# Folding two masked score blocks inside their PSUM bank, and a row minimum over 128 columns

**Profiler page.** The page is one execution under the profiler, slowest core; times in us unless marked ns, Lnnn a source line. Parts: engine busy times, 40 slices in busy tenths (PEclk is TensorE's granted clock), DMA queues, the critical chain, the costliest instruction groups (busy, mean ns, idle before and its releaser), DMA issues.

```text
span 738.4 us, 13821 instructions
## 1 busy us (share of the span) xinstructions
PE 718.1 (97%) x3692; PEld 604.5 (82%) x3692; DVE 573.5 (78%) x1932; ACT 412.7 (56%) x1122; POOL 394.5 (53%) x466
## 2 busy tenths in 40 slices
PE   8899789999999999999999999999999999998998
PEld 6688567888888888888888888888888888887786
DVE  6898867877787877777787777777777787788795
ACT  3324376656765576557655766576656665654320
POOL 0674358634964477438653765368535853462420
PEclk9999999999999999999999999999999999999999
DMA  8140003100220022002100120003000300020002
GB/s 278 54 169 15 1 1 99 44 1 1 73 71 1 0 71 64 7 0 71 57 14 0 57 71 14 0 30 98 14 0 0 104 24 1 0 115 1 1 29 86
DMA packets 25842, 32.12 MB, mean 44 GB/s; under 512 B 5833, under 2 KB 14281, under 8 KB 25298
## 3 DMA queue, kind: packets, MB, share of 16 engines
q1 hardware_dynamic: 25232, 30.69, 13.0%
q10 hardware_dynamic: 578, 1.05, 0.4%
HBM read 27.54 MB, written 4.19 MB: 43 GB/s over the span
## 4 chain that ended last, share of the span: by engine, by line
PE 83%; DVE 10%; issue 2%; POOL 2%; ACT 2%; DMA 1%; SPq 0%; DVEq 0%; POOLq 0%
PE bank L1102 32%; PE bank L1160 22%; PE bank L1145 8%; PE bank L1124 6%; PE bank L1068 5%; PE bank L1132 3%; PE bank L1121 2%; PE bank L1085 1%; POOL wo_lo L360 1%; DVE stats L674 1%; PE bank L1122 1%; PE bank L1111 1%; DVE swap L689 1%; PE bank L1053 1%; DVE xnT_lo L696 1%
## 5 line engine op out<-in xcount | busy, mean ns | idle before, releaser
L368 POOL TENSOR_TENSOR swap<-swap,rope 128x512 f32<-128x512 f32 x80 | 104.4, 1305 | 130.0 <-ACT swap L523 130.0
L549 ACT ACTIVATE bank<-sm,nmax 128x128 f32<-128x128 f32 x128 | 47.6, 372 | 144.7 <-DVE prob L813 143.6
L375 POOL TENSOR_SCALAR_AFFINE_SELECT pT_hi_lo<-pT_hi_lo 128x256 fp32r<-128x256 f32 x128 | 52.4, 410 | 135.3 <-DVE pT_hi_lo L828 135.2
L523 ACT ACTIVATE swap<-bank 64x512 f32<-64x512 f32 x160 | 95.0, 594 | 11.2 <-PE bank L1102 6.8
L557 ACT ACTIVATE pT_hi_lo<-bank 128x256 fp32r<-128x256 f32 x128 | 49.0, 383 | 77.6 <-PE bank L1132 55.2
L385 POOL TENSOR_TENSOR q_lo<-rot,q_hi 128x512 fp32r<-128x512 f32 x64 | 82.9, 1295 | 7.5 <-ACT q_hi L531 7.5
L828 DVE TENSOR_TENSOR pT_hi_lo<-bank,pT_hi_lo 128x256 fp32r<-128x256 f32 x128 | 53.8, 420 | 36.9 <-ACT pT_hi_lo L557 34.7
L1160 PE MATMUL bank<-wo_hi,oT_hi 128*128 128x512 f32 x256 | 74.6, 413 | 0.3 <-DVE x L841 0.3
L1102 PE MATMUL bank<-xnT_hi,wq_hi 128*128 128x512 f32 x256 | 71.5, 391 | 2.1 <-DVE v_lo L797 1.4
L1102 PE MATMUL bank<-xnT_lo,wq_hi 128*128 128x512 f32 x256 | 73.4, 390 | 0.0
L1102 PE MATMUL bank<-xnT_hi,wq_lo 128*128 128x512 f32 x256 | 72.3, 395 | 0.0
(11 more groups left out here) (150 smaller groups left out, 1745.7 us busy)
## 6 DMA issues: line engine op xcount, KB each, us to landing
raw<-in_L_attn_wq SPq DMA_DIRECT2D x32, 256.0 KB, 3.0
raw<-in_L_attn_wo SPq DMA_DIRECT2D x32, 256.0 KB, 2.7
x<-in_L_attn_x SPq DMA_DIRECT2D x4, 512.0 KB, 7.3
raw<-in_L_attn_wk SPq DMA_DIRECT2D x8, 256.0 KB, 2.6
raw<-in_L_attn_wv SPq DMA_DIRECT2D x8, 256.0 KB, 2.6
out<-x SPq DMA_DIRECT2D x8, 256.0 KB, 2.0
raw<-in_L_ffn_W_base ACTq DMA_DIRECT2D x4, 256.0 KB, 5.2
wb_keep_hi<-q_hi SPq DMA_DIRECT2D x1, 1024.0 KB, 4.8
```

The costliest lines, as they stand in the source:

```text
L368: nc.gpsimd.tensor_tensor(w, w, tab, ALU.mult).then_inc(t2_done, 1)
L375: nc.gpsimd.affine_select(pT_both[:, :, 2, h, :], pT_both[:, :, 1, h, :].bitcast(F32), pattern=[[0, 2], [1, P]], compare_op=ALU.is_ge, fil ...
L523: last = nc.scalar.activation(swap[a:a + half, m % 2, :], A[m % 2][b:b + half, :], ACT.Copy)
```

**Timings so far.**

| | before |
|---|---|
| median of 3 runs | 740.03 us (739.24 to 740.05) |
| the profiled execution | 740.12 us, span 738.4 us |
| TensorE matmul busy | 718.1 us (97%) |
| VectorE busy | 573.5 us (78%) |
| ScalarE busy | 412.7 us (56%) |
| GpSimd busy | 394.5 us (53%) |
| mean granted TensorE clock | 0.995 of full speed |
| share of the chain that ended last | TensorE 83%, VectorE 10% |

**Reference program.**

```python
q = (x @ wq).reshape(B, S, N_Q_HEADS, HEAD_DIM)
k = (x @ wk).reshape(B, S, N_KV_HEADS, HEAD_DIM)
v = (x @ wv).reshape(B, S, N_KV_HEADS, HEAD_DIM)
q, k = _rope(q, pos), _rope(k, pos)
qg = q.reshape(B, S, N_KV_HEADS, G, HEAD_DIM)
scores = jnp.einsum('bqhgd,bshd->bhgqs', qg, k) * sm_scale
allowed = (j <= i) & (j > i - 128)
scores = jnp.where(allowed, scores, neg)
attn = jax.nn.softmax(scores, axis=-1)
out = jnp.einsum('bhgqs,bshd->bqhgd', attn, v).reshape(B, S, 32 * 128)
return out @ wo
```

**Change tried.** The fused add of the mask with a minimum over 256 columns, and the pairwise reduction that then folds 256 columns to 128, are replaced. A predicated copy overwrites the older key block in the bank with the newer one wherever the mask is not zero, and a plain reduction takes the minimum over the 128 columns that result, into nmax. The second exponential reads the folded block from the bank and no longer from prob. The first row block's add (L805) and fused minimum (L810) and the small memset stay.

```diff
@@ softmax_exp @@
                 for i, (lo, hi) in enumerate(((0, P), (P, 2 * P))):
-                    src = prob[:, s % 2, 2 * P:3 * P] if i else sm[:, s % 2, 0:P]
+                    src = S[s % 2][:, 2 * P:3 * P] if i else sm[:, s % 2, 0:P]
@@ softmax_min @@
                 nc.vector.tensor_tensor(sm[:, s % 2, 0:P], sc[:, P:2 * P], mask[:, 0:P], ALU.add).then_inc(part_done, 1)
-                nc.vector.tensor_tensor_reduce(sm[:, s % 2, P:3 * P], sc[:, 2 * P:4 * P], mask[:, P:3 * P],
-                                               1.0, FMAX, ALU.add, ALU.min, nmax[:, s % 2, 1:2]).then_inc(part_done, 1)
+                nc.vector.copy_predicated(sc[:, 2 * P:3 * P], mask[:, P:2 * P].bitcast(I32), sc[:, 3 * P:4 * P]).then_inc(part_done, 1)
                 dve.wait_ge(part_done, 2 * u + 2)
                 nc.vector.memset(gate[:, :], 0.0)
                 nc.vector.tensor_tensor_reduce(sm[:, s % 2, 0:P], sc[:, 0:P], sm[:, s % 2, 0:P], 1.0, FMAX,
                                                ALU.add, ALU.min, nmax[:, s % 2, 0:1])
-
-                nc.vector.tensor_reduce(prob[:, s % 2, 2 * P:3 * P], sm[:, s % 2, P:3 * P].rearrange("p (a n) -> p n a", a=2),
+                nc.vector.tensor_reduce(nmax[:, s % 2, 1:2], sc[:, 2 * P:3 * P],
                                         axis=mybir.AxisListType.X, op=ALU.min).then_inc(min_done, 1)
```

**After the run.** About level: a run takes 0.43% less time than it did.

The kernel became faster: 736.12 us (median of 6 runs, 735.94 to 737.06) against 739.63 us for the kernel before (6 runs, 738.85 to 740.07). The ratio is 0.9957, with a 95% interval from 0.9947 to 0.9968, so 0.3 to 0.5%. The forecast was 738.1 us, with a range that ended at 736.9 us, above the measured time.

The account below looks back on a forecast made before the run. TensorE was taken to bound the kernel almost everywhere. Gains of 1.4 us in the last half group and 0.6 us in the start-up, together 2.0 us, took 740.03 to 738.1 us; range 736.9 to 739.8 us.

Parts of the forecast that it names:

- Where the change can pay: Only where TensorE idles: 4.3 us of the attention's 24 us start-up, 2.8 us from 655 to 680 us.
- The fall of that busy time: Over the kernel, VectorE's busy time falls by some 35 to 45 us, nearly all of it to no effect.
- The length of one minimum: In each unit, the softmax minimum on VectorE gets 0.23 us shorter, taken between 0.14 and about 0.28 us.
- The exponential's input: In each unit's exponential, the input moves from SBUF to PSUM; nothing was counted for it.
- The last half group: From 653 to 675 us the chain passes through six minima, 0.23 us shorter each: 1.4 us gained.
- The start of the attention: In the start-up, two or three shortened minima are on the chain: 0.6 us gained.
- The strongest way to a slower end: In-bank copy takes about 0.9 us; eight or nine chain minima bring 3 us, 743 us; slower by over 0.2%: chance 0.07.

**Why the prediction was wrong, and where it was right.**

The main cause of the measured outcome is that each softmax minimum became 0.28 us shorter on VectorE, which shortened the kernel in the few units in which TensorE waits for VectorE. With the change in the first 16 units alone 1.90 us went between the attention's first minimum and the start of its last half group; with it in the last 15 alone 1.11 us went from there to the end; and with it in the 97 in between nothing went (ratio 0.9998, 0.9989 to 1.0007). The whole change gave 1.83 and 1.11 us in the same two places. A reduction of 0.20 us put back into each unit took back 1.12 and 0.78 us of them.

Where the change can pay. The prediction said that only the start of the attention and the last half group can gain, since TensorE is busy for all of the 520 us from 135 to 655 us. Right: the run with the middle units alone shows it, with VectorE's busy time 25 us lower and the time unmoved. The fall of that busy time with the whole change was forecast at 35 to 45 us; it was 33.6 us, a little less.

The length of one minimum. It was put at 0.23 us shorter, between 0.14 and 0.28 us, in case the predicated copy should be dearer than an add of the same width. The copy took 285 ns and the add 279 ns, and the chain's minimum went from 1.23 to 0.95 us, so the upper end was true. The cautious middle cost 0.05 us per unit.

The exponential's input. It was counted as nothing. Reading the bank in place of SBUF took 32 ns off that exponential (352 to 320 ns), and from one early unit's minimum to the next one's the chain shrank by 0.315 us (17.11 to 15.85 us over four units), not by 0.28 us. This part was read from the two traces and was not tried by itself.

The last half group. Forecast were six minima of 0.23 us, 1.4 us; it was 1.11 us. Six minima of 0.28 us would have made 1.7 us. That much wasn't there, because the chain changed hands. Before, VectorE, with its releasers, held the chain from 653 to 675 us. The first and the last of the six minima there:

```profile
654.71 0.20 DVE sm L805
...
673.22 0.20 DVE sm L805
```

The chain of the kernel after, in that stretch:

```profile
658.20 0.23 PE bank L1130 x2
...
659.89 0.20 DVE sm L805
660.09 0.20 DVE bank L806
...
663.10 0.36 PE bank L1119
...
668.88 2.99 PE bank L1158 x12
```

Now TensorE holds it up to 658.4 us and again from 663.1 us, and one minimum is left on it. TensorE's waits there fell from 2.7 to 1.3 us. The count of minima on the old chain was an upper bound here, since TensorE took the chain over once most of its own waits were gone.

The start of the attention: the step that failed. It said "in the start-up two or three are on it: 0.6 us". Five were on it, one behind the other, and the stretch gained 1.83 us. The kernel before has this chain of waits, of which only the starts of the minima are shown:

```profile
87.48 0.20 DVE sm L805
...
91.35 0.20 DVE sm L805
...
95.76 0.20 DVE sm L805
...
100.17 0.20 DVE sm L805
...
104.59 0.20 DVE sm L805
```

These five units, with minimum and exponential shorter, gave 1.58 us (87.48 to 115.39 us before, 86.51 to 112.84 us after). What is left of the 1.83 us, 0.25 us, is about what a sixth minimum gives, that of the eighth unit. VectorE's addition out of the bank of the output matmuls (L841) comes right behind it, and by the code the next output matmuls may not start before that addition has ended. Before, they came late (start us, us, what):

```profile
119.56 0.68 DVE L841 TENSOR_TENSOR x<-bank,x 128x512 f32<-128x512 f32 x1
...
119.95 0.38 PE L1132 MATMUL bank<-ident,prob 128*128 128x128 f32 x2
...
120.39 0.93 PE L1160 MATMUL bank<-wo_hi,oT_hi 128*128 128x512 f32 x3
```

After, they did not:

```profile
116.73 0.68 DVE L839 TENSOR_TENSOR x<-bank,x 128x512 f32<-128x512 f32 x1
...
117.43 0.38 PE L1130 MATMUL bank<-ident,prob 128*128 128x128 f32 x2
...
117.56 1.17 PE L1158 MATMUL bank<-wo_hi,oT_hi 128*128 128x512 f32 x4
```

Before, the output matmuls start 0.44 us after the transposes ahead of them, and 0.15 us after the addition's end; after, 0.13 us behind the transposes, so 0.31 us earlier. No row names the addition as what they waited for. But in all six traces they start 0.14 to 0.15 us after its end. In the four with the old minimum or the extra reduction in the first group that is 0.34 to 0.44 us behind the transposes; in the two with the new minimum there it is 0.13 and 0.16 us.

The missed term of 1.2 us is more than the 0.3 us by which the last half group was overrated, and puts the kernel at 2.94 us faster in place of 2.0 us. Taken off the 740.03 us from which the forecast started, that makes 737.1 us, still inside the range of 736.9 to 739.8 us. The forecast of 738.1 us missed the measured 736.12 us by 2.0 us, and about 1.0 us of that lies outside the two stretches that the change shortened.

Of that 1.0 us, 0.4 us is the starting point. The forecast took 740.03 us, the median of three runs of the kernel before; six runs have 739.63 us.

The last 0.6 us go with the clock. The medians of the result differ by 3.5 us, those of the runs at full clock by 2.93 us. Of the six runs of the changed kernel none had a mean clock under 0.997, while 11 of 30 runs of before had 0.995, at 1.1 us more. Since no run at 0.995 fell among the six, the ratio probably flatters the change a little. Whether the changed kernel really keeps the clock better can't be told from six runs; none of the changed instructions runs before 86 us, and in the trace of before the stretches with a clock of 0.91 lay between 30 and 88 us.

The strongest way to a slower end was a copy inside the bank of 0.9 us. It took 0.285 us.

**What to carry to other kernels.**

Where one engine is busy for the whole of the steady part, look for the gain at its ends, and count there how often the shortened operation stands on the chain of waits, one by one: 31 of 128 units carried the whole effect here. At the start of the attention the engines ran one behind the other, and each of five units paid in full; in the last half group the gain stopped once TensorE hardly waited. Look also for operations that come right behind the shortened one and hold up something else, as the addition did here. And the starting point of a forecast has a scatter of its own: the median of three runs lay 0.4 us above that of six here. For differences under half a per cent, compare runs of equal granted clock, or split the trace at events that both kernels have, ahead of the change and behind it.

**What the runs showed of the hardware.**

A predicated copy of 128 fp32 columns with source and destination in one PSUM bank takes 285 ns, about as long as an add of that width (279 ns) and a plain minimum over it (287 ns). The old minimum over 256 columns with the fused add took 414 ns, and a separate read of its accumulator 82 ns. In the chain, operations of 279 and 285 ns follow one another at 0.20 us, so an operation's mean duration overstates what it adds.

An exponential over 128 columns that writes to PSUM takes 352 ns from SBUF and 320 ns from PSUM.

Over six traces the same stretch ahead of the attention took 86.1 to 87.4 us, and runs of one kernel with a mean granted clock of 0.995 take 1.1 us more than those with 1.0.
